# Three edits in a chain of transformer layers: the order of the routed experts' products on PE, row sums shared between GpSimd and PE, and two normalisations made by ScalarE from the same sums

**Profile.** One profiled execution on the slowest core, in us unless ns is written; L12 is line 12 of the kernel. 1 busy time (PEld: TensorE's weight loads), 2 busy tenths in 40 slices (PEclk: granted clock), 3 DMA queues, 4 the chain that ended last, 5 costly groups with the idle time before them and its releaser, 6 DMA issues. The chain is left out here.

```text
span 1391.8 us, 26670 instructions
## 1 busy us (share of the span) xinstructions
PE 1222.9 (88%) x9285; PEld 697.0 (50%) x9285; DVE 1078.6 (77%) x2834; ACT 794.0 (57%) x1090; POOL 339.3 (24%) x340
## 2 busy tenths in 40 slices
PE   6899999999999999999997888278499599799993
PEld 4544444444444444444444553167256467677772
DVE  5599999999999999999963888545267555676675
ACT  4438878878888878887884451011044353245551
POOL 5410000000000000000002330375222235767652
PEclk9869999999999999999998996555799899989997
DMA  5714511221221221310110116384720000223244
GB/s 184 281 69 160 191 61 74 89 82 65 89 80 41 89 89 59 119 59 4 56 59 1 46 61 198 44 170 112 273 91 1 0 1 30 59 69 86 75 132 134
DMA packets 76974, 124.75 MB, mean 90 GB/s; under 512 B 14132, under 2 KB 48290, under 8 KB 76779
## 3 DMA queue, kind: packets, MB, share of 16 engines
q1 hardware_dynamic: 69739, 110.02, 23.2%
q0 software_dynamic: 7104, 13.02, 4.1%
HBM read 61.20 MB, written 66.29 MB: 92 GB/s over the span
## 5 line engine op out<-in xcount | busy, mean ns | idle before, releaser
L774 DVE TENSOR_REDUCE mx<-psum 128x1 f32<-128x512 f32 x1024 | 619.7, 681 | 13.6 <-PE psum L649 10.4
L731 ACT ACTIVATE probs<-psum 128x1024 f32<-128x1024 f32 x512 | 520.3, 1026 | 152.6 <-PE psum L661 152.2
L649 PE MATMUL psum<-akT,aqT 32*128 32x512 f32 x1024 | 379.7, 510 | 10.5 <-DVE mx L774 2.4
L680 PE MATMUL psum<-probs,vaug 128*32 128x256 f32 x4096 | 321.4, 392 | 0.2
L661 PE MATMUL psum<-aqT,akT 32*128 32x512 f32 x1024 | 257.3, 495 | 0.1
L649 PEld LDWEIGHTS psum<-akT,aqT 32*128 32x128 f32 x1024 | 180.3, 187 | 61.9 <-DVE mx L774 48.7
L661 PEld LDWEIGHTS psum<-aqT,akT 32*128 32x128 f32 x1024 | 96.1, 182 | 198.4 <-issue 165.1
L680 PEld LDWEIGHTS psum<-probs,vaug 128*32 128x32 f32 x4096 | 84.3, 108 | 121.2 <-ACT probs L731 67.7
L413 POOL TENSOR_TENSOR vaug<-vrows,bv_sb 128x256 f32<-128x256 f32 x16 | 11.5, 729 | 494.7 <-PE psum L680 494.7
L2103 POOL DMA_INDIRECT pair_rows<-yo,dest x78 | 77.4, 993 | 45.9 <-DVE dest L2601 30.9
L2094 POOL DMA_INDIRECT slot_rows<-slotrows,slot x64 | 62.3, 974 | 30.0 <-issue 25.9
(11 more groups left out here) (308 smaller groups left out, 1751.3 us busy)
## 6 DMA issues: line engine op xcount, KB each, us to landing
slot_rows<-pads SPq DMA_DIRECT2D x32, 585.0 KB, 4.4
pick_rows<-zeros SPq DMA_DIRECT2D x48, 256.0 KB, 2.3
yk<-pick_rows SPq DMA_DIRECT2D x8, 1536.0 KB, 7.8
aqT<-query_operands SPq DMA_DIRECT2D x16, 512.0 KB, 3.8
akT<-key_operands SPq DMA_DIRECT2D x16, 512.0 KB, 4.6
xg<-slot_rows SPq DMA_DIRECT2D x78, 65.0 KB
query_operands<-qhi SPq DMA_DIRECT2D x8, 512.0 KB
key_operands<-khi SPq DMA_DIRECT2D x8, 512.0 KB
```

What stands on the lines that cost most here:

```text
L649: last = e.matmul(bank[:], qT[g][r, i * P:(i + 1) * P], kT[g][r, c * 512:(c + 1) * 512], start=True, stop=True)
L680: last = e.matmul(ctxp[h * R:(h + 1) * R, q], vaug[g][:, kt, h, :], probs[:, (2 * k + h // 2) % SLOTS, h % 2, q], start=(kt == 0 and part ...
L731: a.activation(probs[:, n % SLOTS, :, :], scores[:, n % 2, :, :], ACT.Exp)\
L774: dve.reduce_max(mx[:, h, i, c:c + 1], bank[:], X_AXIS).then_inc(tp_free, 1)
```

**Old kernel.**

| | before |
|---|---|
| median of 3 runs | 1395.53 us (1395.07 to 1396.35) |
| profiled execution | 1393.68 us, span 1391.8 us |
| busy over the span | PE 88%, VectorE 77%, ScalarE 57%, GpSimd 24% |

**Task.**

```python
def _layernorm(x, axis=-1, eps=1e-05):
    m = jnp.mean(x, axis=axis, keepdims=True)
    v = jnp.var(x, axis=axis, keepdims=True)
    return (x - m) / jnp.sqrt(v + eps)
...
        h = jax.nn.silu(jnp.einsum('ecd,eid->eci', xb, w1)) * jnp.einsum('ecd,eid->eci', xb, w3)
        yb = jnp.einsum('eci,edi->ecd', h, w2)
...
        y = jnp.zeros_like(xf).at[tok].add(contrib * wf[:, None])
...
        h = layer_norm(x, ln1_g, ln1_b)
        q = (h @ wq).reshape(b, n, HEADS, DH).transpose(0, 2, 1, 3)
        k = (h @ wk).reshape(b, n, HEADS, DH).transpose(0, 2, 1, 3)
        v = (h @ wv).reshape(b, n, HEADS, DH).transpose(0, 2, 1, 3)
        attn = linear_attn(q, k, v)
        attn = attn.transpose(0, 2, 1, 3).reshape(b, n, d)
        x = x + attn @ wo + bo
...
    x = x + _L0_ffn_ref(_layernorm(x, axis=-1), ...)
    x = x + _L1_attn_ref(_layernorm(x, axis=-1), ...)
```

**Change tried.** In the routed experts PE's order becomes: products by w1 of a group, turning of the next group, down products of the group before, products by w3. The weights of w1 and w3 have semaphores of their own, and the loads are issued in the order in which PE frees the buffers. ScalarE's Silu starts after the products by w1, and VectorE scales the results of the group before ahead of the product of the hidden rows.

In combine and attend GpSimd adds the first three results of each row to the last three, in all chunks but the first, and PE adds the three sums with three products. GpSimd also computes -mean*r (shift), r*r2 (hscale) and -mean*r*r2 (hshift), where r and r2 are the two reciprocal deviations. ScalarE makes h = X*hscale + hshift and XO = X*r + shift; VectorE's pass that wrote XO is gone.

```diff
@@ -1287,17 +1288,21 @@
 
 def pick_weights(t, sb, sem):
     w = {"up": sb("w1b", [P, WB5, 2, EG5 * I0]), "down": sb("w2b", [I0, WB5, EG5 * D])}
-    w["up_in"], w["down_in"] = ([sem(f"p6_{n}_weights_{i}") for i in range(WB5)] for n in ("up", "down"))
+    w["gate_in"], w["up_in"], w["down_in"] = ([sem(f"p6_{n}_weights_{i}") for i in range(WB5)]
+                                              for n in ("gate", "up", "down"))
+
+    def load_gate(sp, g):
+        sp.dma_start(w["up"][:, g % WB5, 0, :], t["w1T"][:, g * EG5 * I0:(g + 1) * EG5 * I0])\
+            .then_inc(w["gate_in"][g % WB5], 16)
 
     def load_up(sp, g):
-        for a, n in enumerate(("w1T", "w3T")):
-            sp.dma_start(w["up"][:, g % WB5, a, :], t[n][:, g * EG5 * I0:(g + 1) * EG5 * I0])\
-                .then_inc(w["up_in"][g % WB5], 16)
+        sp.dma_start(w["up"][:, g % WB5, 1, :], t["w3T"][:, g * EG5 * I0:(g + 1) * EG5 * I0])\
+            .then_inc(w["up_in"][g % WB5], 16)
 
     def load_down(sp, g):
         sp.dma_start(w["down"][:, g % WB5, :], t["w2T"][:, g * EG5 * D:(g + 1) * EG5 * D])\
             .then_inc(w["down_in"][g % WB5], 16)
-    w["load_up"], w["load_down"] = load_up, load_down
+    w["load_gate"], w["load_up"], w["load_down"] = load_gate, load_up, load_down
     return w
 
 
...
@@ -1348,11 +1353,16 @@
         def _(sp):
             for s in t["spent5"]:
                 sp.sem_clear(s)
-            for g in range(WB5, NGR):
-                sp.wait_ge(up, g - WB5 + 1)
-                t["w5"]["load_up"](sp, g)
-                sp.wait_ge(down, g - WB5 + 1)
-                t["w5"]["load_down"](sp, g)
+            for g in range(WB5, NGR + 1):
+                if g < NGR:
+                    sp.wait_ge(gated, g - WB5 + 1)
+                    t["w5"]["load_gate"](sp, g)
+                if g > WB5:
+                    sp.wait_ge(down, g - WB5)
+                    t["w5"]["load_down"](sp, g - 1)
+                if g < NGR:
+                    sp.wait_ge(up, g - WB5 + 1)
+                    t["w5"]["load_up"](sp, g)
 
             for i in range(YB):
                 sp.wait_ge(sct[i], 16 * GT * (NGR // YB))
...
@@ -1399,17 +1409,17 @@
                     last = e.transpose(ps[g % 2][:, k * P:(k + 1) * P], xg[:, g % AHEAD, k, 0:D], t["ident"][:])
                 last.then_inc(turned, 1)
 
-            def hidden_rows(g):
-                e.wait_ge(turned_sb, g + 1)
-                e.wait_ge(up_in[g % WB5], 32 * (g // WB5 + 1))
-                if g >= 2:
-                    e.wait_ge(hrd, g - 1)
-                for a in range(2):
-                    for x in range(EG):
-                        last = e.matmul(ps[2 + 2 * a + g % 2][0:I0, x * CAP:(x + 1) * CAP],
-                                        up_w[:, g % WB5, a, x * I0:(x + 1) * I0],
-                                        xT[:, g % 2, x * CAP:(x + 1) * CAP], start=True, stop=True)
-                last.then_inc(up, 1)
+            def hidden_rows(g, a):
+                if a == 0:
+                    e.wait_ge(turned_sb, g + 1)
+                    if g >= 2:
+                        e.wait_ge(hrd, g - 1)
+                e.wait_ge((gate_in, up_in)[a][g % WB5], 16 * (g // WB5 + 1))
+                for x in range(EG):
+                    last = e.matmul(ps[2 + 2 * a + g % 2][0:I0, x * CAP:(x + 1) * CAP],
+                                    up_w[:, g % WB5, a, x * I0:(x + 1) * I0],
+                                    xT[:, g % 2, x * CAP:(x + 1) * CAP], start=True, stop=True)
+                last.then_inc((gated, up)[a], 1)
 
             def down_rows(g):
                 e.wait_ge(down_in[g % WB5], 16 * (g // WB5 + 1))
...
@@ -1424,11 +1434,12 @@
 
             turn(0)
             for g in range(NGR):
-                hidden_rows(g)
+                hidden_rows(g, 0)
+                if g + 1 < NGR:
+                    turn(g + 1)
                 if g:
                     down_rows(g - 1)
-                if g + 1 < NGR:
-                    turn(g + 1)
+                hidden_rows(g, 1)
             down_rows(NGR - 1)
 
         @block.scalar
...
@@ -1439,7 +1450,7 @@
 
             turned_rows(0)
             for g in range(NGR):
-                a.wait_ge(up, g + 1)
+                a.wait_ge(gated, g + 1)
                 if g >= 2:
                     a.wait_ge(hrd, g - 1)
                 a.activation(silu[:, g % 2, :], ps[2 + g % 2][0:I0, :], ACT.Silu).then_inc(sil, 1)
...
@@ -1478,13 +1489,14 @@
 
             addresses(0)
             for g in range(NGR):
+                if g:
+                    results(g - 1)
                 dve.wait_ge(sil, g + 1)
+                dve.wait_ge(up, g + 1)
                 if g >= 2:
                     dve.wait_ge(down, g - 1)
                 dve.tensor_tensor(hid[:, g % 2, :], silu[:, g % 2, :], ps[4 + g % 2][0:I0, :], ALU.mult)\
                     .then_inc(hrd, 1)
-                if g:
-                    results(g - 1)
                 if g + 1 < NGR:
                     addresses(g + 1)
                 t["w7"]["add_shift"](dve, g)
...
@@ -1613,19 +1627,40 @@
 
         @block.gpsimd
         def _(pool):
+            def add_pairs(c):
+                pool.wait_ge(ld[c % YB], 16 * (c // YB + 1))
+                y = yk[c % YB]
+                pool.tensor_tensor(y[:, :, 0:PAIRS * D], y[:, :, 0:PAIRS * D], y[:, :, PAIRS * D:K0 * D], ALU.add)\
+                    .then_inc(paired, 1)
+
+            pool.memset(minus[:], -1.0).then_inc(minus_set, 1)
             pool.wait_ge(ld8, LOADED)
+            add_pairs(1)
+            pool.wait_ge(minus_set, 1)
             for i in range(NC + 4):
                 if there(i - 1):
                     c = i - 1
-                    pool.wait_ge(h_r, c + 1)
+                    pool.wait_ge(xo_r, (c + 1) * CH)
                     xc = XO[:, tiles(c), :]
                     pool.tensor_tensor(xc, xc, bo[:].unsqueeze(1).broadcast_to([P, CH, D]), ALU.add)\
                         .then_inc(biased, 1)
                 if there(i):
                     pool.wait_ge(own, (i + 1) * DEV_STEPS)
                     v = rv[:, :, tiles(i)]
+                    pool.tensor_tensor(shift[:, tiles(i)], ms[:, tiles(i), 0], minus[:], ALU.mult)
                     pool.tensor_tensor(v, v, t["neg_half"][:, 0:2 * CH].rearrange("p (a k) -> p a k", a=2),
-                                       ALU.pow).then_inc(rst, 1)
+                                       ALU.pow).then_inc(powered, 1)
+                    pool.wait_ge(powered, 2 * i + 1)
+                    stand_alone(pool)
+                    pool.tensor_tensor(hscale[:, tiles(i)], rv[:, 0, tiles(i)], rv[:, 1, tiles(i)], ALU.mult)
+                    pool.tensor_tensor(shift[:, tiles(i)], shift[:, tiles(i)], rv[:, 0, tiles(i)], ALU.mult)\
+                        .then_inc(powered, 1)
+                    pool.wait_ge(powered, 2 * i + 2)
+                    stand_alone(pool)
+                    pool.tensor_tensor(hshift[:, tiles(i)], shift[:, tiles(i)], rv[:, 1, tiles(i)], ALU.mult)\
+                        .then_inc(rst, 1)
+                if there(i + 2):
+                    add_pairs(i + 2)
                 b = ended(i - 4)
                 if b is not None:
                     pool.wait_ge(own2, (b + 1) * MEAN_STEPS)
...
@@ -1638,12 +1673,15 @@
             e.wait_ge(ld8, LOADED)
 
             def sum_rows(c):
-                e.wait_ge(ld[c % YB], 16 * (c // YB + 1))
+                n = PAIRS if c else K0
                 if c:
+                    e.wait_ge(paired, c)
                     e.wait_ge(xs, c)
-                for s in range(K0):
+                else:
+                    e.wait_ge(ld[0], 16)
+                for s in range(n):
                     last = e.matmul(ps[0][:], t["ident"][:], yk[c % YB][:, :, s * D:(s + 1) * D],
-                                    start=(s == 0), stop=(s == K0 - 1))
+                                    start=(s == 0), stop=(s == n - 1))
                 last.then_inc(summed, 1)
 
             def turn(c):
...
@@ -1733,12 +1771,18 @@
         def _(a):
             a.wait_ge(ld8, LOADED)
 
-            def normalise_again(c):
-                a.wait_ge(xo_r, c + 1)
+            def normalise(c, part):
+                for k in part:
+                    tile = c * CH + k
+                    a.activation(XO[:, tile, :], X[:, tile, :], ACT.Identity,
+                                 bias=shift[:, tile:tile + 1], scale=rv[:, 0, tile:tile + 1]).then_inc(xo_r, 1)
+
+            def normalise_twice(c):
+                a.wait_ge(rst, c + 1)
                 for k in range(CH):
                     tile = c * CH + k
-                    last = a.activation(h[:, c % 2, k, :], XO[:, tile, :], ACT.Copy,
-                                        scale=rv[:, 1, tile:tile + 1])
+                    last = a.activation(h[:, c % 2, k, :], X[:, tile, :], ACT.Identity,
```

(29 more changed lines are left out.)

**After the run.** Run time went down by 0.94%.

The changed kernel took 1384.34 us (median of four executions, 1376.43 to 1387.67) against 1395.94 us: a ratio of 0.9906, 95% interval 0.9877 to 0.9935; by the medians 11.6 us fewer.

What follows compares the result with a forecast made beforehand. The prediction took GpSimd's last scatter to set the end of the routed experts and PE, without gaps from 1019 to 1078 us, to bound combine and attend; 8 + 14 = 22 us fewer gave 1373.5 us, 8 in 10 between 1364 and 1384.

Steps and rivals of the forecast that it cites:

- 8 from the routed experts: Routed experts: with the new order PE stays ahead of GpSimd, whose last scatter ends the stage; about 8 us fewer.
- 8.9 us of waits for PE: Routed experts: of the 18.5 us GpSimd's 32 scatters stood idle, 8.9 us were waits for PE's results.
- the term of 14 us: Combine and attend, where PE has no gap from 1019 to 1078 us: together about 14 us fewer.
- 18.6 us for seven shorter sums: Combine and attend: three products in place of six cut PE's row sums from 5.32 to 2.66 us, in seven chunks 18.6.
- 3 us in the first chunks: Combine and attend: the first two chunks hang on the chain of sums, statistics, power and normalising; some 3 us given back.
- 3 us for ScalarE's added work: Combine and attend: ScalarE's added normalising costs about 1 us in every second chunk, 3 us.
- 1 us at the end: End of combine and attend: the gap of 2.92 us shrinks by about 1 us, since VectorE's step leaves the chain.
- GpSimd's time (8.0 us a chunk in a period of 9): Combine and attend: GpSimd carries pair sum (3.8 us), bias, power (1.65 us) and small steps: 8.0 us, below some 9 us.
- The rival named, the lower clock on all of the stage (1408 us): Combine and attend: denser chain opens PE gaps, clock falls, some 35 us of products at half speed: 1408 us; slower 0.04.

**Why the prediction was right, and what it mis-sized.**

The kernel was said to become 22 us faster, 8 from the routed experts and 14 from combine and attend, to 1373.5 us, with 8 chances in 10 for 1364 to 1384 us. It became 11.6 us faster in the first comparison and 16.2 us in a second one on another occasion, 1384.34 and 1379.69 us. So the way was right and the size too large: the first median lies 0.3 us above the upper end of the range, with about half the forecast gain, and the second inside it.

**The main cause of the gain** is two stages that each end sooner: the routed experts because GpSimd hardly waits for PE's results any more (its scatters' idle time fell from 18.5 to 11.8 us), combine and attend because PE's row sum of a chunk takes 2.74 us in place of 5.32. With the new order of the routed experts alone the kernel took 1387.13 us against 1395.9 us; with combine and attend alone changed it took 1385.85 us.

**Routed experts: right in mechanism and size.** The prediction read 8.9 us of waits for PE in GpSimd's scatters and expected about 8 us back once PE's results came early. The new order with its loads, alone, measured 8.8 us, and the traced stage fell by 7.4 us. Of the 11.8 us of idle time that the scatters have left, 9.6 us are mere steps between instructions, and PE waits for gathers. GpSimd bounds the stage.

**Combine and attend: right in sign, the term of 14 us was mis-sized.** The stage alone measured 10.0 us, and its trace with the full change 9.8 us. The forecast was 18.6 us for seven shorter sums, less 3 us in the first chunks, less 3 us for ScalarE's added work, plus 1 us at the end. The sums gave 18.1 us (7 x 2.58); the other three parts, from the traces:
- The first chunks were to give back 3 us. They gave back 6.1 us: at the turning of q ahead of the sums of chunk 3 the lead of the changed kernel had fallen from 8.03 to 7.06 us, so both sums' savings (2 x 2.58 us) and 1.0 us more were lost. The chain from the start of the first sum to the turning of its rows was as long as before (15.3 against 15.2 us), so the shorter second sum only left a gap of 3.81 us where there had been 1.03 us, and behind it the two projections ran at a mean granted clock of 0.55, 5.27 us in place of 3.01. This is the step that failed most.
- The gap in every second chunk was sized at 1 us and is 1.20 us, where PE waits for the exponential that ScalarE makes behind the added normalising. The three chunks with it gained 4.1 us less than their shorter sums, and a fourth 0.3 us less.
- The end of the stage gave 2.3 us, not 1: the gap ahead of the last turning of h shrank from 2.92 to 2.22 us, and the product behind it, which had run at the lower clock before (3.31 us), ran at the full one (1.88 us).

Together 18.1 - 6.1 - 4.4 + 2.3, which is the 9.8 us of the trace but for rounding.

**What was not seen at all: GpSimd's sum and VectorE's scaling steps exclude each other.** The prediction added up GpSimd's time (8.0 us a chunk in a period of 9) and took the two engines as independent; that the whole change keeps its gain all the same is luck in this respect. With the pair sums alone, and VectorE still normalising, the kernel took 1398.66 us, 2.8 us more than before: four scaling steps took 4.21 us beside a pair sum of 3.43 us, and 1.11 us without one. With the same pair sums moved ahead of the power the four steps were back at 1.11 us and the kernel took 1392.16 us, 4.4 us less than before. The normalisation on ScalarE without pair sums took 1399.74 us, 3.2 us more than before. So neither half of this edit pays where it stands, and both together save 10.0 us: ScalarE's pass takes VectorE's out of the pair sum's way. Why the normalisation alone costs time is open but for its place: half of the 3.1 us that the traced stage lost lies in the first chunks.

The collision is not quite gone from the changed kernel. In chunk 1 (the second of the eight) a scaling step of VectorE on four elements a partition, on the way to the power, meets the pair sum (timeline of the changed kernel):

```profile
994.19 3.42 POOL L1633 TENSOR_TENSOR yk<-yk 128x1536 f32<-128x1536 f32 x1
...
994.37 3.27 DVE L1861 TENSOR_SCALAR rdev<-mean_var 128x4 f32<-128x4 f32 x1
```

In chunks 2 and 4 it meets the bias on GpSimd and takes 1.24 and 1.25 us, in the other five 0.17 us: 826 ns in the mean of the stage against 175 ns before. Two more kinds of scaling steps grew in the same way, from 171 to 289 ns and from 172 to 706 ns in the mean. Such waits count as busy: over the stage they come to 8.2 us, nearly the 8.9 us of the pass that VectorE lost, which is why its busy time did not fall. In chunk 1 PE did not wait for it. In one later chunk it did, for 0.3 us in all: a scaling step met a pair sum, and the product behind it came late (timeline of the changed kernel):

```profile
1043.07 2.31 DVE L1925 TENSOR_SCALAR mean_rstd<-mean_rstd 128x8 f32<-128x8 f32 x1
...
1045.29 0.15 DVE L1903 RECIPROCAL krec<-ksum 128x1 f32<-128x1 f32 x1
...
1045.47 0.35 DVE L1904 SCALAR_TENSOR_TENSOR cmat<-psum,krec,l_block 128x128 f32<-128x128 f32 x1
...
1045.88 1.98 PE L1741 MATMUL psum<-q1T,cmat 128*128 128x512 f32 x4
```

No run removed these waits, so what they cost the kernel in all is open.

The Trainium skill, page "SBUF — State Buffer", section "Who interferes with whom", says that VectorE and GpSimd share a pair of ports, that `tensor_scalar` can take it in its two-port modes, and that of the two the one that comes second "fully blocks" for the whole instruction, while PE and ScalarE never wait. No trace shows the mode of a step; the durations agree with the rule: 4.21 us for VectorE's steps, which began 0.07 us behind the pair sum, against 1.11 us, and 1.64 us for ScalarE's four steps both with the pair sum running and in the run without pair sums.

**The rival named, the lower clock on all of the stage (1408 us), did not come.** The granted clock was 1.00 from 1010 to 1080 us; behind the gap of 3.81 us the turning of h (1.12 us) and the 5.3 us of projections felt the lower one. In the run with the pair sums alone, whose gaps were longer, a row sum ran at the lower clock too.

**What stays open.** The traces of the two stages account for 17 us, the medians show 11.6 and 16.2 us. Executions of one kernel lie up to 12 us apart; in eight traces the stage that picks the slots, ahead of all changed code, began between 844.2 and 852.5 us. Where that start came by 845.6 us the granted clock from 50 to 100 us was 0.62 (four traces); it was 0.59 for starts at 846.6 and 847.1 us, 0.56 for 848.5 and 0.55 for 852.5. That this made the first comparison smaller is likely and was not shown, since its slower executions were not traced. That the two parts alone add up to 18.8 us is within the same spread.

**What to carry to other kernels.**

When work moves to GpSimd, look not only at whether it fits GpSimd's time but at which of VectorE's instructions run beside it: here a scaling step (TENSOR_SCALAR) of four elements a partition or more, met by a GpSimd sum, ended after that sum. An edit may need its partner: pair sums and ScalarE's normalisation cost 2.8 and 3.2 us alone and saved 10.0 us together, so such parts are worth trying both alone and together. Count the chunks of a pipeline that still wait for a chain at its start separately: here a shorter product only became a longer gap there, and PE's granted clock was at its lower level behind that gap of 3.81 us.

**What the runs showed of the hardware.**

- VectorE's TENSOR_SCALAR stood still while GpSimd's pair sum or bias ran, down to four elements a partition (3.27 us instead of 0.17); on one element a partition it did not (0.15 us inside a pair sum). Its product of two tiles in SBUF stood still beside a pair sum too (3.75 us instead of 0.69), but not beside GpSimd's power (0.69 us). Its reductions, its BATCH_NORM_STATS2 and its additions with an input in PSUM did not: 0.69 and 0.87 us for the addition and the statistics beside a pair sum, as without one. GpSimd's pair sum took 3.40 to 3.46 us whatever VectorE did.
- GpSimd's addition of 1536 elements a partition took 3.44 us, less than three times the 1.27 us of one of 512.
- ScalarE's step with a scale and a bias for each row (Identity) took 482 ns in the mean, that with a scale only (Copy) 390 ns, at 128 elements a partition.
